# A four-layer graph network on one core: edges packed without holes, and attention in groups of 512 edges

### What is the reference?

```python
# layer 0: three rounds
ht = logmap0(h, c)
agg = segment_sum(edge_weight[:, None] * ht[src], dst)
# layer 1: attention (slope 0.01); el has a part from edge_attr_16 @ W1
e = leaky_relu(er[dst] + el)
ex = exp(e - segment_max(e, dst)[dst])
h = segment_sum(x_t[src] * (ex / segment_sum(ex, dst)[dst])[:, None], dst)
# layer 2: perceptron on the edges
h = relu(concatenate([x[src], x[dst], edge_attr_8]) @ W1 + b1)
out = segment_sum(h @ W2 + b2, dst)
# layer 3: attention (slope 0.2)
e = leaky_relu(el[src] + er[dst])
rst = segment_sum(softmax_over_dst(e)[:, None] * z[src], dst) + bias
```

### What does the change do?

1. Edges are packed without holes. A group of 256 edges may now lie in several tiles. The work is a list of items, each a pair of group and tile, padded to 832 (`NG`) as before; the fetched rows, however, are those of the 784 groups (`NGR`) alone, in 49 blocks (`NCH`) and not 52. An edge that is not of the item's tile falls outside the one-hot matrix. The item's tile and group are packed in one word that engines read into registers.
2. The rows' buffer `G` is a ring of 4 blocks (8 in attention), addressed by a register. The queue of SyncE counts rows that have come (`rows_here`).
3. Attention works in groups of 512 edges (`CA` = 4 columns), 440 items in a pass for 392 groups. The node's score and the running maximum reach the edges by one float32 matmul per column with 2 columns of result, in place of six bfloat16 ones. `V`, `OHT` and `ZR` have two buffers, as many as PSUM has for each use.
4. In an attention step VectorE makes the new item's scores and one-hot first, and then the later stages of earlier items.
5. In the first pass ScalarE's queue fetches the records by group (16 DMAs of 2 columns for each 16 items), stores the 8 attributes by item in HBM, and brings the sources' indices from the order of items to that of groups (16 DMAs more). What attention needs of the edges is unpacked during the second pass. No filling of the holes is left.

```diff
-NG = -(-((N_EDGES + T * (GE - 1)) // GE) // BODY) * BODY
+CA = 4
+BODY_A = 8
+NGR = KC // 2
+NCH = NGR // BODY
+NG = -(-(-(-N_EDGES // GE) + T - 1) // BODY) * BODY
 PLACED = [2, 3, 5, 9, 15, 15]
 ACT_BINS = 28
...
 SCHED = 7
+SCHED_A = 4
...
+NGA = KC // CA
...
-AHEAD = 3
+AHEAD = 5
 ON_CHIP = 4
 ON_CHIP_E = 2
...
+                def rows_of(i, last):
+
+                    for h in range(2):
+                        end = min(BODY // 2 * (h + 1), fetched(n))
+                        for q in range(BODY // 2 * h, end):
+                            sp.wait_ge(gathered[LANDS[n]][q], i * 32 + (landed(n) + 32))
+                            if PLAN[n][0] != ATT or q % 2 == 1:
+                                sp.sem_inc(rows_here, 1)
+                        if not last:
+                            indices(i + 1, h)
+                    for q in range(fetched(n), BODY):
+                        if PLAN[n][0] == GCN:
+                            sp.wait_ge(taken[q - fetched(n)], i + (n * NCH + 1))
+                        else:
+                            sp.wait_ge(taken_e, i + 1)
+                        sp.sem_inc(rows_here, 1)
+
                 for h in range(2):
...
+                def gathers(i, slot):
...
+                            if kind != ATT:
+                                need(pool, used, i * (BODY * each) + ((before_n + q - BODY + 1) * each - late))
+                            elif q % 2 == 0:
+                                need(pool, used, i * BODY_A + (before_n + q // 2 - 2 * BODY_A + 1))
                             pool.sem_inc(go, 1)
                             for c in range(2):
...
-                                    out=G[:, 2 * q + c, :], out_offset=None, in_=table,
+                                    out=(GA if kind == ATT else G)[:, slot * 2 * BODY + 2 * q + c, :], out_offset=None, in_=table,
                                     in_offset=bass.IndirectOffsetOnAxis(ap=idx[:, h, j:j + 1], axis=0),
                                 ).then_inc(gathered[LANDS[n]][q], 16)
...
+                if kind == ATT:
+                    for c in range(PEELED_A):
+                        gathers(c, c % RING_A)
+                    with pool.Fori(0, (NCH - PEELED_A) // RING_A) as i:
+                        for k in range(RING_A):
+                            gathers(i * RING_A + (PEELED_A + k), (PEELED_A + k) % RING_A)
+                    continue
+                gathers(0, 0)
+                with pool.Fori(0, NCH // RING) as i:
+                    for k in range(RING):
+                        gathers(i * RING + (k + 1), (k + 1) % RING)
 
...
+
+                def own_scores(g, u, r, words):
+                    need(v, v_ready, g * 2 + (2 * kb - 14))
+                    if u % 4 == 0:
+                        v.wait_ge(rows_here, (words[u + 3 + LAG] & 511) + (ROWS_BEFORE[n] + 1))
+                    scores = GA_groups[:, bass.ds(words[u + LAG] & 63, 1), :, D].rearrange("p a s -> p (a s)")
+                    v.tensor_tensor(EL[:, r, :], scores, own_score[:, ds(g * CA, CA)], ALU.add).then_inc(el_ready, 1)
+
+                def one_hot(g, u, q):
+
+                    need(v, oht_ready, g + (eb - 3))
+                    v.tensor_tensor(OHB_A[:, q, :, :], iota_b[:, :].unsqueeze(1).to_broadcast([P, CA, P]),
+                                    DLw[:, CA * u:CA * u + CA].unsqueeze(2).to_broadcast([P, CA, P]),
+                                    ALU.not_equal).then_inc(oh_ready, 1)
+
...
+                def node_score(g, r, t):
+
+                    need(v, of_edge, g + (kb - 7))
+                    move(pair[:, r, 0:1], small["er"][:, bass.ds(t, 1)]).then_inc(b_done, 1)
...
+                def shift(g, r, u):
+                    last, first = pair[:, (r - 1) % 8, 1:2], RESw[:, u + LAG:u + LAG + 1]
+                    v.wait_ge(a_done, g * 3 + (3 * kb + 3))
+                    need(v, shift_ready, g + kb)
+                    need(v, dm_done, g + (kb - 6))
+                    v.scalar_tensor_tensor(pair[:, r, 1:2], last, first, sr["a2"][:, r:r + 1],
+                                           ALU.max, ALU.min).then_inc(shift_ready, 1)
+
+                def exponents(g, r):
+
+                    e0 = g * 2 + 2 * kb
+                    nodes_of = ps_e[r % 2][:, 0:2 * CA].rearrange("p (s k) -> p k s", k=2)
+                    v.wait_ge(of_edge, g + (kb + 1))
+                    v.tensor_tensor(u_[:, r, :], EL[:, r, :], nodes_of[:, 0, :], ALU.add).then_inc(e_done, 1)
+                    yield
+                    v.wait_ge(e_done, e0 + 1)
...
+                def weigh(g, r, slot):
+
+                    v.wait_ge(p_ready, g + (kb + 1))
+                    got = GA_groups[:, bass.ds(slot, 1), :, 0:D].rearrange("p a s c -> p (a s) c")
+                    v.tensor_tensor(ZR_A[:, r % 2, :, 0:D], got,
+                                    ZR_A[:, r % 2, :, D].unsqueeze(2).to_broadcast([P, CA, D]), ALU.mult).then_inc(zr_ready, 1)
...
+                def step(u, i, words):
+
+                    def live(back):
+                        return not isinstance(i, int) or 0 <= BODY_A * i + u - back < NA
+
+                    g = i * BODY_A + u
+                    edges = exponents(g - 3, (u - 3) % 8) if live(3) else iter(())
+                    if live(0):
+                        own_scores(g, u, u % 8, words)
+                        one_hot(g, u, u % 4)
+                    if live(4):
+                        weigh(g - 4, (u - 4) % 8, words[u - 4 + LAG] & 63)
+                    if live(2):
+                        largest(g - 2, (u - 2) % 8)
+                        node_score(g - 2, (u - 2) % 8, words[u - 2 + LAG] >> 9)
+                    next(edges, None)
+                    if live(2):
+                        bound(g - 2, (u - 2) % 8)
+                    next(edges, None)
+                    if live(2):
+                        sloped_bound(g - 2, (u - 2) % 8)
+                    next(edges, None)
+                    if live(2):
+                        shift(g - 2, (u - 2) % 8, u - 2)
+                    if live(5):
+                        add_up(g - 5, (u - 5) % 8, words[u - 5 + LAG] >> 9)
+
+                def body(u, i):
+                    for u in range(BODY_A) if u is None else [u]:
...
+            def unpack_a(j):
+
+                at_start = own.n
+                for h in range(2):
+                    buf = pack_buf[h]
+                    half = BODY_A // 2
+                    v.wait_ge(pack_in[h], j * (16 * half) + (16 * half + 8 * BODY * ITER))
+                    v.wait_ge(unpacked, j * 2 + (2 * ITER + h + 1))
+                    at = ds((j * 2 + h) * PIECE, PIECE)
+                    tile_of = TIA[:, ds((j * 2 + h) * half, half)].unsqueeze(2).to_broadcast([P, half, CA])
+                    own.count(move(DLA[:, at], buf[:, :, DST_AT].bitcast(I32)))
+                    tt(prod16[:, :, :], buf[:, :, E16_AT:E16_AT + D16],
+                       ve[:, :].unsqueeze(1).to_broadcast([P, PIECE, D16]), ALU.mult)
+                    local = DLA[:, at].rearrange("p (g s) -> p g s", s=CA)
+                    own.count(v.scalar_tensor_tensor(local, tile_of, -float(P), local, ALU.mult, ALU.add))
+                    reduce64(EAV[:, at], prod16[:, :, :])
+                    own.count(v.tensor_scalar(MASK[:, at], DLA[:, at], 0.0, None, ALU.is_lt))
+                    stt(MASK[:, at], DLA[:, at], float(P - 1), MASK[:, at], ALU.is_gt, ALU.add)
+                    ts(MASK[:, at], MASK[:, at], NO_SCORE, None, ALU.mult)
+                    own.wait()
+                    v.tensor_tensor(EAV[:, at], EAV[:, at], MASK[:, at], ALU.add).then_inc(unpacked, 1)
...
+                def matrices(g, q, r):
+
+                    a.wait_ge(oh_ready, g + (gb + 1))
+                    a.wait_ge(el_ready, g + (eb + 1))
+                    need(a, x_ready, g + (kb - 1))
+                    for c in range(CA):
+                        o = a.activation(V_A[:, r % 2, c, :], OHB_A[:, q, c, :], ACT.Identity, scale=-BIG,
+                                         bias=EL[:, r, c:c + 1])
+                        if c % 2 == 1:
+                            o.then_inc(v_ready, 1)
+                    need(a, agg_ready, g + (gb - 3))
+                    a.activation(OH_A[:, q, :, :], OHB_A[:, q, :, :], ACT.Identity, scale=-1.0, bias=ones[:, 0:1])
+                    a.wait_ge(mt_ready, g + (eb + 1))
+                    need(a, of_edge, g + (kb - 1))
+                    a.activation(OHT_A[:, r % 2, :, :], ps_m[r % 2][:, :].rearrange("p (s c) -> p s c", s=CA),
+                                 ACT.Identity, scale=-1.0, bias=ones[:, 0:1]).then_inc(oht_ready, 1)
 
                 def body(u, i):
-                    for u in range(BODY) if u is None else [u]:
-                        if not isinstance(i, int) or 0 <= BODY * i + u - 1 < NG:
-                            matrices(i * BODY + (u - 1), (u - 1) % BODY, (u - 1) % 8, (u - 1) % 8)
```

(93 more changed lines are left out.)

822 lines of the change are left out of this document (455 added, 367 removed).

### What does the profiler show before the change?

One profiled execution on the slowest core, in us unless ns is written; L12 is line 12 of the kernel. 1 busy time (PEld: TensorE's weight loads), 2 busy tenths in 40 slices (PEclk: granted clock), 3 DMA queues, 4 the chain that ended last, 5 costly groups with the idle time before them and its releaser, 6 DMA issues.

```text
span 14473.0 us, 400585 instructions
## 1 busy us (share of the span) xinstructions
PE 9746.3 (67%) x94470; PEld 8816.7 (61%) x94471; DVE 10317.1 (71%) x47961; ACT 5084.8 (35%) x16333; POOL 10529.2 (73%) x10828
## 2 busy tenths in 40 slices
PE   0000006777778888788887788888577777888888
PEld 0000006777767777677777677777455555777777
DVE  7870007777776666666666888888888887888888
ACT  1000000000000000000000788888577676777777
POOL 3777777777767777677777677777577776677776
PEclk9995557888888888888888555555788888555555
DMA  2101112222211111111111111111111111111111
GB/s 101 26 25 26 26 26 47 41 41 41 40 27 27 27 27 27 27 27 27 27 27 25 30 28 27 27 27 27 23 26 26 26 26 24 30 28 28 28 28 30
DMA packets 496417, 441.99 MB, mean 31 GB/s; under 512 B 289869, under 2 KB 315085, under 8 KB 494926
## 3 DMA queue, kind: packets, MB, share of 16 engines
q0 software_dynamic: 346368, 334.42, 13.9%
q1 hardware_dynamic: 149454, 102.38, 2.5%
HBM read 364.93 MB, written 65.20 MB: 30 GB/s over the span
## 4 chain that ended last, share of the span: by engine, by line
PE 39%; issue 18%; DVE 16%; POOL 14%; DVEq 8%; ACT 3%; DMA 2%; ACTq 0%; POOLq 0%; SPq 0%
PE bank L1559 16%; PE bank L1534 11%; POOL packed L450 9%; POOL G L469 4%; DVEq L732 4%; PE bank L1616 3%; PE bank L1628 3%; DMA G<-table,idx 2%; DVE OH L749 2%; PE bank L1605 1%; PE bank L1718 1%; PE bank L1547 1%; DVEq L734 1%; PE bank L1632 1%; DVE OHT L788 1%
## 5 line engine op out<-in xcount | busy, mean ns | idle before, releaser
L469 POOL DMA_INDIRECT G<-table,idx x9256 | 9007.0, 973 | 3237.1 <-issue 2497.9
L1452 ACT ACTIVATE OHB<-bank,const 128x512 bf16<-128x512 f32 x159 | 109.2, 687 | 6718.5 <-PE bank L1547 6718.5
L1559 PE MATMUL bank<-UZ,OHT 128*128 128x192 bf16 x15600 | 2093.5, 261 | 543.5 <-DVE OHT L788 543.5
L1534 PE MATMUL bank<-G,OH 128*128 128x64 f32 x9984 | 1683.9, 300 | 589.0 <-DVE OH L749 449.6
L450 POOL DMA_INDIRECT packed<-Y,slab_pos x1568 | 1522.0, 971 | 671.5 <-issue 495.4
L1559 PE MATMUL bank<-UZ,V 128*128 128x192 bf16 x14976 | 1994.0, 259 | 0.0
L1534 PEld LDWEIGHTS bank<-G,OH 128*128 128x128 f32 x9984 | 1494.1, 217 | 760.2 <-DVE OH L749 678.6
L1559 PEld LDWEIGHTS bank<-UZ,OHT 128*128 128x128 bf16 x15600 | 1511.1, 111 | 583.0 <-DVE OHT L788 561.4
L1534 PE MATMUL bank<-ZR,OH 128*128 128x65 f32 x6656 | 1765.4, 419 | 1.8 <-DVE ZR L887 1.8
L1534 PEld LDWEIGHTS bank<-ZR,OH 128*128 128x128 f32 x6656 | 1623.8, 334 | 2.1 <-DVE ZR L887 2.0
L749 DVE TENSOR_SCALAR OH<-const,DL,W 128x128 f32<-128x128 f32 x4992 | 1560.6, 367 | 0.2 <-issue 0.2
(11 more groups left out here) (303 smaller groups left out, 21034.3 us busy)
## 6 DMA issues: line engine op xcount, KB each, us to landing
G<-table,idx POOLq DMA_INDIRECT x9256, 2.5
packed<-Y SPq DMA_DIRECT2D x42, 640.0 KB, 17.7
UZ<-packed SPq DMA_DIRECT2D x104, 256.0 KB, 2.7
Y<-in_payload SPq DMA_DIRECT2D x98, 256.0 KB
packed<-Y,slab_pos POOLq DMA_INDIRECT x1568
table<-Y SPq DMA_DIRECT2D x6, 1690.0 KB, 5.5
idx<-SRC SPq DMA_DIRECT2D x624, 8.0 KB
X<-in_x SPq DMA_DIRECT2D x1, 1568.0 KB, 8.0
```

What stands on the lines that cost most here:

```text
L469: pool.indirect_dma_start(out=G[:, 2 * q + c, :], out_offset=None, in_=table, in_offset=bass.IndirectOffsetOnAxis(ap=idx[:, h, j:j + 1], a ...
L1534: o = pe.matmul(ps_a[r % 2][:, 0:w], OH[:, q, c, :], parts[c], start=c == 0, stop=c == 1)
L1559: o = pe.matmul(ps_rows[c // 2][:, c % 2 * 3 * D:(c % 2 + 1) * 3 * D], tile_hot(tile)[:, c * P:(c + 1) * P], table_parts[:, tile, :, :].re ...
```

### How fast was the old version?

| | us |
|---|---|
| median of 3 runs (lowest, highest) | 14483.36 (14475.38, 14483.87) |
| span of the profiled execution | 14473.0 |
| GpSimd (POOL) busy | 10529.2 (73%) |
| VectorE (DVE) busy | 10317.1 (71%) |
| TensorE matmul (PE) busy | 9746.3 (67%) |
| ScalarE (ACT) busy | 5084.8 (35%) |

### What was predicted before the run?

GpSimd's issue of indirect DMAs was taken as the bound: 14483 less 675 us for 534 gathers gives 13808; adding 40 (perceptron), 100 (first two passes), 20 (start) and 50 (attention) gives 14020 us, range 13750 to 14420.

### What happened to the run time?

The edit saved 3.4% of the run time.

The changed kernel takes 13,982.39 us (13,979.38 to 13,985.07) beside 14,479.37 us of the kernel before: a ratio of 0.9658, 95% interval 0.9644 to 0.9672. It is 3.4% faster. The forecast was 14,020 us.

What follows compares the result with a forecast made beforehand.

Steps and rivals of the forecast that it cites:

- The price of a gather: All passes: 534 gathers removed at 1.264 us each, the spacing in the second attention, give 675 us, all on the path.
- GpSimd as the bound: Whole kernel: GpSimd's issue of indirect DMAs sets the time, one gather every 1.264 to 1.28 us.
- 39 us of GpSimd's waits: Second attention before the change: only 39 us of GpSimd's waits were for another engine, read as gathers setting the pass.
- TensorE nearly binds in attention: Attention: TensorE needs 1.11 us a column at clock 0.50, GpSimd allows 1.126; float32 weight loads come on top.
- the 50 us put down for it: Attention: 50 us added in all because TensorE nearly binds.
- The rival, a chain over two buffers at 5.6 us an item: Attention: shift, matmul, exponents, weights take 2460 us a pass; small DMAs add 300 in first pass; near 14900; slower 0.11.
- What the change adds elsewhere: Outside attention: perhaps 100 us in the first two passes, 40 in the perceptron, 20 before the first gather.
- VectorE's ranking would end about when the filling did: Before the scatter: the 1568 scatters start no earlier, as ranking ends about when the removed filling did.
- the 7% that the forecast names: Layer 0 and perceptron: other engines still handle 832 items, plus register loads, in 7% less time.
- the terms that it added, 210 us: Additions to the count's 13808 us: perceptron 40, first two passes 100, chain before the first gather 20, attention 50.

### Why was the prediction right, and where not?

The kernel became 3.4% faster (13,982 us, forecast 14,020, range 13,750 to 14,420). The main cause is that GpSimd makes 534 indirect gathers fewer (8,722 in place of 9,256) at an unchanged 1.26 to 1.30 us each, in passes whose time the gathers set. That they set it is shown by the kernel before with every second gather left out: the second and third pass of layer 0 fell by some 295 us each, the first by 103, the perceptron's by 138. In the changed kernel the three passes of layer 0 are 283 us shorter together and the perceptron's 120. The attention passes are 168 us shorter; there fewer gathers were needed, but would not have been enough, as told below. Lost again were 81 us before the first gather.

- **The price of a gather: right.** The forecast took 1.264 us from the spacing in the second attention. Spacing after the change is 1.28, 1.27, 1.29, 1.27, 1.29 and 1.28 us in the six passes, with medians of 1.249. At 1.28 the 534 gathers are 684 us, 9 more than forecast. The old structure with 784 in place of 832 groups took 13,795 us, which is the count's price to the microsecond; but that run also took 6% of the other engines' work, so it does not prove the cause alone.
- **GpSimd as the bound: right in layer 0 and the perceptron, only half of it in attention.** This is the step that was wrong: the forecast read 39 us of GpSimd's waits in 2,000 as the sign that gathers alone set attention. With every second gather left out, the old attention passes took 2,258 and 2,136 us, beside 2,240 and 2,139 with all. A chain of TensorE and VectorE, at a granted clock of 0.50, was just as long: 2.16 us an item in which TensorE is busy 98% and VectorE 93%, and some 4 us more at each block of 16. Fewer gathers alone, with 832 items of 256 edges kept, would thus have left attention where it was; and the new form alone, with all 1,664 gathers, would have stayed near 2,080 us and the border, since GpSimd needs that long at 1.249 us each. Both are worked out from these runs and were not run by themselves; by this reckoning the 168 us needed both.
- **Why the new form of attention is shorter.** It has 440 items of 512 edges, and with half of the gathers its passes take 2,101 and 2,046 us. A column of 128 edges is no faster in it: 4.51 us for 4 columns, 1.13 each, beside 2.16 to 2.26 us for 2. What shrank is the stop at each block of 32 columns, from some 4.3 to at most 0.7 us, so that a block takes some 36.7 us and not 40.0. Why the stop is shorter was not separated.
- **TensorE nearly binds in attention: right, and the 50 us put down for it were too few.** The forecast put TensorE's 1.11 us a column beside GpSimd's 1.126. TensorE is busy 97% in the second attention and takes 1.13 us a column. Beyond the price of the fewer gathers at 1.28 us each, the two passes are 18 and 60 us longer. With three bfloat16 matmuls in place of each float32 one they became 38 and 46 us shorter, and the kernel took 13,902 us.
- **The rival, a chain over two buffers at 5.6 us an item: did not happen.** The step is 4.5 us, and it is TensorE's own work.
- **What the change adds elsewhere: too much in the passes of layer 0 and the perceptron, too little at the start.** The forecast added 100 us in the first two passes, 40 in the perceptron and 20 before the first gather. Against the old passes less 1.28 us a gather, the three passes of layer 0 took 7, 19 and 14 us more and the perceptron's 5 less, while the start took 81 more. Five record fetches and one reordering, 16 issues each at some 0.6 us on one queue, stand in a row ahead of the first gather; with half of the first fetches issued on SyncE's queue and the reordering put ahead of the fifth fetch the start became 24 us shorter and the kernel 13. That VectorE's ranking would end about when the filling did was near: scattering starts at 169 us and not 157. (The gathers of layer 0 fell by 5.8%, not by the 7% that the forecast names; no term hangs on it.)
- **The order inside the attention step: not in the forecast, and worth little.** The new item's one-hot made last and not first took 30 to 40 us off, made in the middle nothing; with the bfloat16 thirds the last place cost 60 us.

That the sum came within 38 us is in part luck: the terms that it added, 210 us, came to some 194, but as 81, 40, -5 and 78 us where 20, 100, 40 and 50 were forecast (start, layer 0, perceptron, attention).

What is left to win by fewer gathers is small now: with half of them the changed kernel takes 13,658 us, 2.3% less, while the kernel before fell by 5.7% to 13,659. The best kernel that was run, with bfloat16 thirds, a shorter start and the unpacking spread over two passes, takes 13,868 us, a ratio of 0.9577 to the kernel before.

### What carries over to other kernels?

An engine that hardly ever waits need not be the only one that sets the time: two chains can be equally fast, and then relieving either alone gains nothing. Halve the work of the suspected engine and read each stage by itself, in the kernel before as well as after; a run that cuts all engines' work alike cannot tell them apart. Look at a matmul with few result columns by its weight load: here one of 2 columns with float32 weights took nearly as long as one of 65, and exact bfloat16 parts of the moving side did the same work in a quarter of the time. And the best order inside a software-pipelined step has to be asked again whenever another engine becomes the bound.

### What did the runs show of the hardware?

- At a granted clock of one half (1.2 GHz), eight float32 matmul records with 2 columns of result held TensorE for about 1.6 us, and eight with 65 columns for about 1.7 us. Twelve bfloat16 matmuls with 2 columns, on 4 different weights, were through in 0.36 us.
- TensorE had a clock of 0.50 in all attention passes of all runs, whether it was busy 97% of the time or 79% (with the bfloat16 thirds, 1267 of 1600 us), and 0.82 to 0.90 on average in the passes of layer 0 and the perceptron. The clock in attention did not tell the variants apart.
- GpSimd's gathers of 128 rows stand 1.249 to 1.252 us apart in the median in every pass of every run where it is not held up, whichever buffer, ring or register they use.
- VectorE's load of registers from SBUF, once a block in the second attention, took 1.60 us for 24 values in the kernel before and 1.10 us for 16 in the changed one.
- The small DMAs of the first pass (832 fetches of 32 KB, 800 copies of 1 KB, and the stores) raised the DMA share from 0.21 to 0.31 in it, and did not slow the gathers: 1.2825 us each, before 1.2814.
